# A two-layer graph network on 50,000 nodes: the normalization pass placed in the preparation stage, with nine row buffers

**Profile.** One profiled execution on the slowest core, in us unless ns is written; L12 is line 12 of the kernel. 1 busy time (PEld: TensorE's weight loads), 2 busy tenths in 40 slices (PEclk: granted clock), 3 DMA queues, 4 the chain that ended last, 5 costly groups with the idle time before them and its releaser, 6 DMA issues. The chain is left out here.

```text
span 2892.5 us, 48869 instructions
## 1 busy us (share of the span) xinstructions
PE 1852.2 (64%) x12706; PEld 1456.7 (50%) x12706; DVE 2040.0 (71%) x7060; ACT 1171.2 (40%) x3211; POOL 1660.2 (57%) x1737
## 2 busy tenths in 40 slices
PE   4630002999999999999991888885455533332333
PEld 1100001999999999999990555553344421221211
DVE  7995654999999999999996799987344533333333
ACT  0000002677777777777761566665122211111111
POOL 0002334777777777777760565654666566676666
PEclk9985555999999999999995899987555555555555
DMA  2006774677767777777660455553344432222221
GB/s 51 0 3 215 241 251 125 161 181 183 183 183 184 182 181 181 185 182 183 180 161 18 124 145 146 146 145 109 97 116 118 108 76 61 65 69 59 67 61 48
DMA packets 400271, 374.38 MB, mean 129 GB/s; under 512 B 60255, under 2 KB 342270, under 8 KB 397033
## 3 DMA queue, kind: packets, MB, share of 16 engines
q1 hardware_dynamic: 360856, 276.76, 35.0%
q0 software_dynamic: 31360, 64.76, 10.7%
q10 hardware_dynamic: 7806, 29.98, 2.6%
HBM read 227.43 MB, written 147.13 MB: 129 GB/s over the span
## 5 line engine op out<-in xcount | busy, mean ns | idle before, releaser
L1696 DVE TENSOR_TENSOR_SCAN conv_sT<-keep,conv_sT,conv_pT 128x128 f32<-128x128 bf16 x390 | 186.8, 479 | 491.5 <-DMA t<-conv_res 207.3
L1677 PE MATMUL conv_pm<-w,conv_sT 128*128 128x128 f32 x784 | 282.1, 463 | 389.5 <-DVE conv_res L1703 262.0
L814 POOL DMA_INDIRECT att_xsd<-xt,ends_i x392 | 390.7, 997 | 94.8 <-issue 94.4
L1677 PEld LDWEIGHTS conv_pm<-w,conv_sT 128*128 128x128 f32 x784 | 197.2, 312 | 485.5 <-issue 329.3
L995 PE MATMUL att_kvc<-att_hm,w_kv 128*128 128x128 f32 x2352 | 297.2, 276 | 0.0
L1108 DVE TENSOR_TENSOR att_kvm<-att_kvc,att_rel_in 128x1024 f32<-128x1024 f32 x196 | 240.1, 1225 | 64.7 <-PE att_kvc L1008 59.2
L995 PEld LDWEIGHTS att_kvc<-att_hm,w_kv 128*128 128x128 f32 x2352 | 280.9, 193 | 0.0
L939 ACT ACTIVATE att_nhb<-att_nxr 128x128 f32<-128x128 f32 x391 | 168.8, 478 | 276.4 <-DMA att_nxr<-xt 276.1
L1656 ACT ACTIVATE conv_row<-conv_row,ats 128x128 f32<-128x128 f32 x196 | 78.7, 401 | 475.0 <-DMA conv_row<-t,idx 440.2
L1625 POOL DMA_INDIRECT out_dram<-conv_res,out_i x196 | 198.1, 1011 | 113.0 <-issue 89.0
L1671 PE MATMUL conv_pT<-ident,conv_row 128*128 128x128 f32 x392 | 168.2, 429 | 124.5 <-issue 88.4
(11 more groups left out here) (240 smaller groups left out, 4758.8 us busy)
## 6 DMA issues: line engine op xcount, KB each, us to landing
att_mask_in_t<-type_row SPq DMA_DIRECT2D x196, 192.0 KB
xt<-xr ACTq DMA_DIRECT2D x23, 1224.0 KB
att_nxr<-xt SPq DMA_DIRECT2D x97, 262.0 KB
att_rel_in<-rel_row SPq DMA_DIRECT2D x196, 128.0 KB
out_dram<-att_not SPq DMA_DIRECT2D x97, 256.0 KB
ta<-att_nhs SPq DMA_DIRECT2D x97, 256.0 KB
xr<-in_x_dram SPq DMA_DIRECT2D x22, 1088.0 KB
xd_rows<-att_xsd SPq DMA_DIRECT2D x196, 65.5 KB
```

Of the source, the lines that this page charges most:

```text
L814: pool.indirect_dma_start(out=xsd[:, v, k, :], out_offset=None, in_=xt, in_offset=bass.IndirectOffsetOnAxis(ap=ends_i[:, n, k:k + 1], axis ...
L1677: nc.tensor.matmul(pm[:, k % 2, 0:D], sT[:, k % R], w[:], start=True, stop=True).then_inc(m_ready, 1)
L1696: dve.tensor_tensor_scan(sT[:, n % R], keep[:, n * P:(n + 1) * P], pT[:, n % 2, 0:P], before, ALU.mult, ALU.add).then_inc(s_ready, 1)
```

**Old kernel.**

| what | value |
|---|---|
| time, median of 3 runs (lowest to highest) | 2891.5 us (2890.67 to 2896.0) |
| profiled execution, its own time | 2894.26 us |
| profiled execution, its span | 2892.5 us |
| busy over the span | PE 64%, DVE 71%, ACT 40%, POOL 57% |
| moved by DMA | 374.38 MB, mean 129 GB/s |
| DMA share and rate, 0 to 50 us | 0.30, 74 GB/s |
| DMA share and rate, 50 to 210 us | 0.00, 0 GB/s |
| loads of x in the normalization pass | 22 of 1088 KB and a last one in two parts |
| writes of `xt` | 23 of 1224 KB |
| VectorE idle in the pass, until a load was in | 60.4 us, the longest 13.8 |
| VectorE idle in the pass, until the power was done | 50.3 us in 23 times |
| lines 692, 696, 698, 701, 703 (VectorE, types, degrees, gate value), one of each | 0.31, 0.23, 0.24, 0.21, 0.18 us |

**Computes.**

```python
N, E, D = 50000, 25000, 128
edge_index = stack([src, dst])                       # dst is sorted
h = maximum(layernorm(x), 0)
x = x + L0(h, node_type_3, edge_index, edge_type_4)  # typed attention: k, q, v by node type, softmax over
                                                     # a node's edges, a gate by type, a second layernorm
h = maximum(layernorm(x), 0)
x = x + L1(h, ..., src, dst)                         # two graph convolutions
# one convolution
out_deg = clip(segment_sum(1, src), 1);  in_deg = clip(segment_sum(1, dst), 1)
h = h * rsqrt(out_deg)
agg = segment_sum(h[src], dst) * rsqrt(in_deg)
return relu(agg @ W + b)
```

**Modification.** The block of the normalization pass is taken out, and its work stands in the preparation block, written out for 23 groups. A group is now 17 successive nodes of each partition's 391, so partitions of one group lie 391 nodes apart in x and in `xt`; the contents of `xt` are the same. There are nine row buffers in place of two, and the first nine loads are issued behind the loads of the edge lists. The degrees and the index go from `at3` in SBUF into the rows by ScalarE, the type flags from `ty_hot` in SBUF by GpSimd, each up to six groups ahead; `attr` and the pass's loads of types are gone. The gate value of a node's type is computed once for all nodes by four VectorE operations. VectorE finishes a group after the statistics of the next one. The last three groups (20 to 22) have rows past the end of x: GpSimd clears 32 partitions before they are loaded in parts.

```diff
@@ -29,10 +29,9 @@
 LO = NT
 NG = 17
 NGROUPS = NT // NG
-GN = NG * P
-LASTN = N - (NGROUPS - 1) * GN
-LASTFULL = LASTN // NG
-LASTREST = LASTN - LASTFULL * NG
+TAIL = N - (P - 1) * LO
+RAGGED = TAIL // NG
+XB = 9
 TG = 7
 TGROUPS = ET // TG
...
 
 
+def type_cols(rows):
+    return rows[:, :, C_TYPE:C_TYPE + K9]
...
+            xr = [lb(f"xr{b}", [P, NG, RW], F32) for b in range(XB)]
+            st = [lb(f"st{b}", [P, NG, 6], F32) for b in range(2)]
+            mv = [lb(f"mv{b}", [P, NG], F32) for b in range(2)]
+            ve = [lb(f"ve{b}", [P, NG], F32) for b in range(2)]
+            mh = lb("mh", [P, NG], F32)
+            tmp = lb("tmp", [P, 3, NG], F32)
+            om = lb("om", [P, LO], F32)
...
+            type_done, so_done, var_ready, rstd_ready, row_ready = (
+                ls("type_done"), ls("so_done"), ls("var_ready"), ls("rstd_ready"), ls("row_ready"))
+            AHEAD = XB - 3
+            xt_g = xt.rearrange("(p l) w -> p l w", p=P)
             with nc.Block() as block:
                 @block.sync
                 def _(sp):
                     for k, (pad, at) in enumerate(((dst_pad, 1), (dst_pad, 0), (dst_pad, 2), (src_pad, 1), (et_pad, 1))):
                         sp.dma_start(rows[:, k], pad[at:at + EP].rearrange("(c q r) -> q c r", c=2, q=HALF)).then_inc(rows_in, 16)
                     sp.dma_start(ty_i[:], type_pad.rearrange("(p l) -> p l", p=P)).then_inc(ty_in, 16)
+
+                    def load(g):
+                        b, l0 = g % XB, g * NG
+                        n = min(max(TAIL - l0, 0), NG)
+                        if g >= XB:
+                            sp.wait_ge(written[b], g // XB * 16)
+                        if n == NG:
+                            rows_g = bass.AP(x.tensor, x.offset + l0 * D, [[LO * D, P], [D, NG], [1, D]])
+                            sp.dma_start(xr[b][:, :, 0:D], rows_g).then_inc(loaded[b], 16)
+                            return
+                        sp.wait_ge(pad_set, g - RAGGED + 1)
+                        x_g = x[0:(P - 1) * LO].rearrange("(p l) d -> p l d", l=LO)[:, l0:l0 + NG]
+                        for p0, p1 in ((0, 112), (112, P - 1)):
+                            sp.dma_start(xr[b][p0:p1, :, 0:D], x_g[p0:p1]).then_inc(loaded[b], 16)
+                        if n:
+                            at = (P - 1) * LO + l0
+                            sp.dma_start(xr[b][P - 1:P, 0:n, 0:D], x[at:at + n].rearrange("(p l) d -> p l d", p=1)).then_inc(loaded[b], 16)
+
+                    for g in range(XB):
+                        load(g)
                     sp.wait_ge(flags_ready, 1)
                     sp.dma_start(keep_row.rearrange("(c q r) -> q c r", c=2, q=HALF), keep_flag[:]).then_inc(stored, 16)
                     for c in range(2):
                         sp.dma_start(node_hot.rearrange("(t k) (p l) -> k p t l", k=SPLIT, p=P)[k], ty_hot[:]).then_inc(stored, 16)
-                    sp.wait_ge(deg_ready, 1)
-                    for k in range(3):
-                        sp.dma_start(attr[k].rearrange("(p l) -> p l", p=P), at3[:, k]).then_inc(stored, 16)
-                    sp.wait_ge(stored, 16 * 9)
+                    sp.wait_ge(t1d_set, 1)
+                    sp.dma_start(t1[EP:EP + 1], t1d[:]).then_inc(stored, 16)
+                    for g in range(XB, NGROUPS):
+                        load(g)
+                    sp.wait_ge(stored, 16 * 7)
 
                 @block.scalar
                 def _(act):
...
                     nc.scalar.activation(power[:], deg[:], ACT.Sqrt).then_inc(powed, 1)
+                    act.wait_ge(deg_ready, 1)
+
+                    def degrees(g):
+                        b = g % XB
+                        if g >= XB:
+                            act.wait_ge(written[b], g // XB * 16)
+                        nc.scalar.activation(xr[b][:, :, C_SO:C_IDX + 1].rearrange("p j k -> p k j"), at3[:, :, g * NG:(g + 1) * NG],
+                                             ACT.Copy).then_inc(so_done, 1)
+                    for g in range(AHEAD):
+                        degrees(g)
+                    for g in range(NGROUPS):
+                        act.wait_ge(so_done, g + 1)
+                        act.wait_ge(type_done, g + 1)
+                        act.wait_ge(row_ready, g + 1)
+                        act.dma_start(xt_g[:, g * NG:(g + 1) * NG], xr[g % XB][:]).then_inc(written[g % XB], 16)
+                        if g + AHEAD < NGROUPS:
+                            degrees(g + AHEAD)
+                    for b in range(XB):
+                        act.wait_ge(written[b], 16 * ((NGROUPS - b + XB - 1) // XB))
...
+                    pool.memset(mh[:], -0.5).then_inc(half_set, 1)
+                    pool.wait_ge(half_set, 1)
+                    pool.wait_ge(ty_ready, 3)
+
+                    def kinds(g):
+                        b = g % XB
+                        if g >= XB:
+                            pool.wait_ge(written[b], g // XB * 16)
+                        pool.tensor_copy(type_cols(xr[b][:]).rearrange("p j (t k) -> p j t k", k=SPLIT),
+                                         ty_hot[:, :, g * NG:(g + 1) * NG].rearrange("p t (j o) -> p j t o", o=1).to_broadcast(
+                                             [P, NG, TYPES, SPLIT])).then_inc(type_done, 1)
+                        if g >= RAGGED:
+                            pool.wait_ge(type_done, g + 1)
+                            pool.wait_ge(rstd_ready, g - AHEAD + 1)
+                            pool.memset(xr[b][96:P, :, 0:D], 0.0).then_inc(pad_set, 1)
+                            pool.wait_ge(pad_set, g - RAGGED + 1)
+                    for g in range(AHEAD):
+                        kinds(g)
+                    for g in range(NGROUPS):
+                        pool.wait_ge(var_ready, g + 1)
+                        pool.tensor_tensor(xr[g % XB][:, :, C_RSTD], ve[g % 2][:], mh[:], ALU.pow).then_inc(rstd_ready, 1)
+                        if g + AHEAD < NGROUPS:
+                            kinds(g + AHEAD)
...
+                    dve.sem_inc(t1d_set, 1)
+                    link(dve.tensor_scalar(om[:], ty_hot[:, 0], a3[:, 0:1], None, ALU.mult))
+                    link(dve.scalar_tensor_tensor(om[:], ty_hot[:, 1], a3[:, 1:2], om[:], ALU.mult, ALU.add))
+                    link(dve.scalar_tensor_tensor(om[:], ty_hot[:, 2], a3[:, 2:3], om[:], ALU.mult, ALU.add))
+                    link(dve.tensor_scalar(om[:], om[:], -1.0, 1.0, ALU.mult, ALU.add))
...
                     dve.sem_inc(deg_ready, 1)
 
+                    def finish(g):
+                        b = g % XB
+                        oms = om[:, g * NG:(g + 1) * NG]
+                        dve.wait_ge(rstd_ready, g + 1)
+                        link(dve.scalar_tensor_tensor(xr[b][:, :, C_NMR], mv[g % 2][:], -1.0, xr[b][:, :, C_RSTD], ALU.mult, ALU.mult))
+                        dve.tensor_tensor(xr[b][:, :, C_RA], xr[b][:, :, C_RSTD], oms, ALU.mult).then_inc(vec, 1)
+                        n[0] += 1
+                        dve.tensor_tensor(xr[b][:, :, C_NA], xr[b][:, :, C_NMR], oms, ALU.mult).then_inc(row_ready, 1)
+
+                    for g in range(NGROUPS):
+                        b = g % XB
+                        parts = sum(1 if h < RAGGED else 3 if h * NG < TAIL else 2 for h in range(b, g + 1, XB))
+                        dve.wait_ge(loaded[b], parts * 16)
+                        if g >= 2:
+                            dve.wait_ge(row_ready, g - 1)
+                        for j in range(NG):
+                            m = dve.bn_stats(st[g % 2][:, j], xr[b][:, j, 0:D])
+                        link(m)
+                        aggregate(st[g % 2], tmp, mv[g % 2][:], ve[g % 2][:], link).then_inc(var_ready, 1)
+                        if g >= 1:
+                            finish(g - 1)
+                    finish(NGROUPS - 1)
+
                 @block.tensor
...
```

More of the change, by code:

```diff
@@ L78, in hgt_then_graphconv @@
         x1_rows = dram("x1_rows", [EP, D], F32)
-        attr = dram("attr", [3, NP], F32)
         type_row = dram("type_row", [ET, 2 * TYPES, P], BF16)
@@ L378, in hgt_then_graphconv @@
             ty_in, ty_ready = ls("ty_in"), ls("ty_ready")
+            loaded = [ls(f"loaded{b}") for b in range(XB)]
+            written = [ls(f"written{b}") for b in range(XB)]
+            t1d_set, half_set, pad_set = ls("t1d_set"), ls("half_set"), ls("pad_set")
+            type_done, so_done, var_ready, rstd_ready, row_ready = (
+                ls("type_done"), ls("so_done"), ls("var_ready"), ls("rstd_ready"), ls("row_ready"))
+            AHEAD = XB - 3
+            xt_g = xt.rearrange("(p l) w -> p l w", p=P)
             with nc.Block() as block:
@@ L583, in _ @@
                     nc.tensor.matmul(offs[:], upper[:], cum[:, LO - 1:LO], start=True, stop=True).then_inc(offs_ready, 1)
[L584 to L599, removed]
@@ L602, in hgt_then_graphconv @@
[L602 to L697, removed]
```

(15 more changed lines are left out.)

**Predicted.** DMA was taken to bind the pass: 44.4 MB at 300 GB/s, 148 us. First write near 226, writes ending near 374, attention near 380, 93 us sooner, gave 2798 us, range 2768 to 2836.

**Effect.** Run time went down by 4.0%.

| | before | changed |
|---|---|---|
| time, median | 2891.6 us (2885.79 to 2896.0, 8 runs) | 2773.67 us (2770.02 to 2781.83, 8 runs) |
| profiled execution, its own time / its span | 2894.26 / 2892.5 us | 2773.59 / 2771.9 us |
| ratio of the times, 95% interval | | 0.9595 (0.9582 to 0.9608) |
| degrees finished | 215.5 us | 217.7 us |
| first statistics | 228.9 us | 217.9 us |

The kernel is 117.9 us faster. The profiled executions put 115.2 us of that before the start of attention. From there to the end it was 2419.9 us before and 2414.5 us after, a difference smaller than the spread of one kernel's own runs, so the later stages are as they were.

The account below looks back on a forecast made before the run.

Parts of the forecast that it names:

- That the stage stands alone, and a saving in it comes through whole: Between degree arithmetic and attention: nothing else starts there and attention waits at a barrier, so each microsecond saved leaves the total.
- That two buffers kept both sides from being full: Normalization pass before: load, statistics and write wait for each other; VectorE busy 29.7 of 50 us, DMA 72% at 243 GB/s.
- 10.3 us a group: Normalization pass of the kernel before: 23 groups taking 237.9 us, 10.3 each.
- the two floors: What remains of the pass: VectorE 113 us; DMA 44.4 MB, 136 us at full occupancy or 183 at 243 GB/s.
- VectorE's floor, 4.9 us a group and 113 us: VectorE in the pass: about 1.2 of 6.1 us a group removed, leaving 23 x 4.9 = 113 us.
- this wait (50.3 us): In the pass, the waits for the power, 50.3 us, most of them counted as removed.
- That the DMA engines bind, not VectorE: Rest of the pass: 14 loads and 23 writes, 44.4 MB, taken as 148 us, against VectorE's 113 us.
- Nine of 23 loads beside the histogram: Nine loads move out of the pass to beside the histogram, where the DMA share is nearly nothing; 14 loads remain.
- The rate of the remaining transfers, "I take 300 GB/s, 148 us": DMA after the degrees: 44.4 MB at an assumed 300 GB/s, 148 us, between 136 us at full occupancy and 183.
- floor of 136 us: DMA at full occupancy, from the two queues' shares: 14/23 of 110 us for loads and 69 us for writes.
- The way to the other side, that nodes 391 apart halve the rate: Transfers in the pass: rate halved to 120 GB/s, stretch 370 us, about 3020 us in all; chance of slower 0.05.

**Why the prediction was right, and where its sum was off.**

The change was forecast to save 93 us (2798 us, range 2768 to 2836); it saved 118 (2773.67 us). The direction, the place and the mechanism were right. Main cause of the outcome: with more buffers, and with VectorE no longer waiting for GpSimd in each group, the DMA engines are kept full during the normalization pass, and 11.4 MB fewer are moved in it (55.9 to 44.4 MB), 10 of them because nine loads now run beside the histogram. Averaged from the degrees to the start of attention, the DMA engines' busy share went from 0.65 to 0.92 (1.00 from the first write to the last bytes) and the rate from 217 to 320 GB/s. 55.9 MB at 217 GB/s are 257 us, 44.4 MB at 320 GB/s are 139 us. At the old rate the smaller amount alone would have taken 205 us, which puts about 52 us down to the bytes and 65 to the rate (counted in the other order, at the new rate, 36 and 82); the degrees end 2.2 us later, which leaves the 115 us measured up to attention.

- **That the stage stands alone, and a saving in it comes through whole.** Right: 115.2 of 117.9 us, and nothing moved beyond the spread of the runs in attention, the convolutions or the histogram beside the loads. The degrees were finished 2.2 us later, much as forecast.
- **That two buffers kept both sides from being full.** Right: with nine buffers alone in the kernel before, the time of a group fell from 9.7 to 8.3 us, which is VectorE's work plus its wait for the power, and attention started 31 us sooner. The "10.3 us a group" of the forecast was an average over 22 groups of 9.7 us and a last one that is cleared and loaded in series, which alone took 16.7 us. The forecast did not name this gap; the changed kernel clears its last buffers ahead and is rid of it. The sum did not suffer, since it was built on the two floors and not on the groups of before.
- **VectorE's floor, 4.9 us a group and 113 us.** Right: writes leave 4.9 us apart while loaded buffers last. It holds only because the factors of a group wait until the next group's statistics are done. With that order undone alone, the wait for GpSimd's power was 3.2 us a group and attention started 52 us later. The forecast counted this wait (50.3 us) among the things removed but did not say how much hung on it. As much hung on the number of buffers: with four in place of nine attention started 54 us later, and by that kernel's trace some 30 us of it came from the last three groups, which were then cleared one group ahead in place of six.
- **That the DMA engines bind, not VectorE.** Right: with about half of the statistics left out VectorE had 34 us less work in 125 us and the stage ended only 4.5 us sooner.
- **Nine of 23 loads beside the histogram.** Right: with those loads put back behind the degrees the stage took 20.6 us longer.
- **The rate of the remaining transfers, "I take 300 GB/s, 148 us".** This is the term that was mis-sized. Measured were 346 GB/s, by which 44.4 MB take 128 us, from the first write (forecast for 226 us, at 227.1) to the last bytes at about 355. That is 20 of the 23 us by which attention started earlier than forecast (357.4 against 380); most of the rest is that attention started 2 us after the last bytes and not 6. The profile before had the better number: 243 GB/s at a share of 0.72 makes 338 GB/s at full engines. I discounted it with nothing in the profile that asked for a discount. The forecast's floor of 136 us was itself too high, since it put the short transfers and all else of the queue down to the loads; the loads and writes took 127.
- **The way to the other side, that nodes 391 apart halve the rate.** It did not happen: the changed kernel moved 392 GB/s for 50 us with this layout, against 345 GB/s with the old layout and nine buffers.

What stays open is the exact split of the 115 us among the parts. They work on the same two floors, so their values (31 us for nine buffers alone in the kernel before; 54 for nine buffers in place of four, 52 for the delayed factors and 21 for the early loads in the changed kernel) were measured in different surroundings and do not add up. The short transfers of attributes and types and the join of the two blocks were not tried alone.

**What to carry to other kernels.**

Where neither the DMA engines nor the compute engine of a loop is full, write down both floors, bytes by the rate at full share and work by engine, before sizing a gain: here they lay 14 us apart, and each single part of the change gave only a part, because the other floor or one leftover wait took over. Take the rate at full engines from the kernel's own profile, as rate over share, in a stretch whose mix of loads and writes is that of the stretch to come. Here the loads' part of the bytes fell from about a half to a third, and 338 GB/s still came close to the 346 measured, but the two kinds differ: in the changed kernel the loads alone come to 273 GB/s of full engines (15.57 MB in 57 us) and the writes alone to 410 (28.83 MB in 70 us). An odd last group that has to be cleared before it is loaded belongs well ahead of its turn; done in its turn it cost 16 us, and three of them, cleared one group ahead, 30 us.

**What the hardware showed that was not expected.**

- **The rate.** The changed kernel moved 392 GB/s for 50 us, loads from and writes to DRAM mixed, and 294 GB/s from 24 to 60 us with loads nearly alone. The Trainium skill (DMA: Bandwidth & Descriptors, "Where 436 GB/s comes from") says that for transfers between HBM and SBUF the HBM side binds, at about 358 GB/s for a core, which is half of what the two cores of a stack share, under a fabric ceiling of 435. Taken as a limit of one core, the first figure does not agree with this trace: 392 is above it, and below the second. The same section tells of a 16 MB transfer at 425 GB/s, and this kernel runs on one core alone; no run here had a second core at work. The share of the profile read 1.07 in that window and 1.14 in the other, so a share of 1 is not a strict limit either.
- **The size of packets.** Between the degrees and attention the queue of the loads moved, in the kernel before (215 to 472 us):

```profile
q1 hardware_dynamic: 25690, 27.01, 38.0%
```

  That is 98 us of all engines, 3.6 us a MB; 12,393 of its packets were between 2 and 8 KB. In the changed kernel 30,688 packets of 507 bytes on average took 57 us for 15.57 MB, 3.7 us a MB. So packets of about 512 bytes cost no more per byte than that mix, in which some 13,000 packets were shorter than 512 bytes; what the longer ones cost by themselves no run shows. The writes, in packets of 8,700 bytes and from SBUF to DRAM, cost 2.4 us a MB. The Trainium skill (DMA: Bandwidth & Descriptors, Specifications) gives 512 bytes as the smallest transfer at line rate. No run here decides it, since no two runs had transfers of one direction and different packets by themselves.
